# Two sets of score matmuls change places in the attention steps of a fused audio-tower kernel

### Which function is being tuned?

```python
q, k, v = split(x @ Wqkv.T + bqkv, 3)          # 8 heads of 16
attn = softmax(einsum('bhqd,bhkd->bhqk', q * scale, k))
ctx  = einsum('bhqk,bhkd->bhqd', attn, v)
x    = layernorm(x + ctx @ Wo.T + bo)          # then W1, gelu, W2, gelu, layernorm
```

### What was edited?

In the loop over the steps of a turn, TensorE issues `scores_by_key` of the present step first and `score_max` of the next step second. Before it was the other way round. Nothing else differs: instructions, buffers and semaphores are the same, as is the first attention of the first four sequences (`first`), which has a loop of its own with `scores_by_key` ahead.

```diff
                 for i, (qq, unit, b, step) in enumerate(steps):
+                    scores_by_key(qq, unit, b, step)
                     if i + 1 < len(steps):
                         score_max(*steps[i + 1])
-                    scores_by_key(qq, unit, b, step)
                     subtract_max(qq, unit, b, step)
```

### What does the profiler show before the change?

One profiled execution on the slowest core, in us unless ns is written; L12 is line 12 of the kernel. 1 busy time (PEld: TensorE's weight loads), 2 busy tenths in 40 slices (PEclk: granted clock), 3 DMA queues, 4 the chain that ended last, 5 costly groups with the idle time before them and its releaser, 6 DMA issues.

```text
span 973.6 us, 22183 instructions; the slowest of 8 cores (965.7 to 973.6 us)
## 1 busy us (share of the span) xinstructions
PE 820.7 (84%) x7688; PEld 555.5 (57%) x7688; DVE 649.0 (67%) x2270; ACT 598.1 (61%) x1102; POOL 448.1 (46%) x643
## 2 busy tenths in 40 slices
PE   5975656888989998889889998889889998886896
PEld 2432434676665556676765466766755576775343
DVE  2443234887874678997765688878746789876266
ACT  2432136688756567787665667888565677875442
POOL 0002023777752245787541347777521457775011
PEclk9995677999999999999899999999899999999798
DMA  4793104424220033243300223342200333340000
GB/s 119 180 290 111 48 1 123 111 77 125 69 65 1 15 98 84 78 109 90 106 1 1 67 68 101 87 124 70 65 1 17 87 94 88 100 124 2 1 0 11
DMA packets 70790, 73.16 MB, mean 75 GB/s; under 512 B 8199, under 2 KB 67607, under 8 KB 70423
## 3 DMA queue, kind: packets, MB, share of 16 engines
q1 hardware_dynamic: 70391, 71.61, 27.4%
q10 hardware_dynamic: 288, 0.14, 0.1%
HBM read 16.45 MB, written 0.99 MB: 18 GB/s over the span
## 4 chain that ended last, share of the span: by engine, by line
PE 40%; POOL 20%; DVE 17%; issue 13%; ACT 5%; DMA 2%; SPq 1%; DVEq 0%; POOLq 0%; ACTq 0%
PE psum L778 10%; PE psum L727 10%; POOL ctx_raw L1404 5%; PE psum L404 5%; DVE neg_max L1085 3%; POOL h1T L1409 3%; POOL xbo L1453 3%; PE psum L510 3%; PE psum L491 3%; DVE sums L1099 2%; POOL rstd L1385 2%; DVE st L1060 2%; PE psum L557 2%; DVE ctx_raw L1093 2%; PE psum L505 1%
## 5 line engine op out<-in xcount | busy, mean ns | idle before, releaser
L1085 DVE TENSOR_REDUCE neg_max<-psum 121x8 bf16<-121x968 f32 x144 | 166.8, 1159 | 40.3 <-PE psum L439 27.1
L1404 POOL TENSOR_TENSOR ctx_raw<-ctx_raw,recip 128x242 f32<-128x242 f32 x144 | 102.3, 711 | 174.9 <-ACT recip L828 174.9
L816 ACT ACTIVATE probs<-psum 121x968 f32<-121x968 f32 x144 | 139.4, 968 | 42.0 <-PE psum L466 41.9
L999 ACT ACTIVATE h1T<-psum,ecols 128x484 f32<-128x484 f32 x128 | 84.1, 664 | 90.3 <-PE psum L727 86.1
L1385 POOL TENSOR_TENSOR rstd<-veps,minus_half 121x4 f32<-121x4 f32 x64 | 64.6, 1010 | 151.5 <-DVE veps L1069 151.5
L778 PE MATMUL psum<-h1T,w 128*128 128x484 f32 x256 | 125.6, 578 | 2.9 <-ACT h1T L999 2.9
L439 PE MATMUL psum<-k_stack,q_stack 96*121 96x121 bf16 (+1 forms) x1152 | 95.0, 228 | 38.7 <-DVE neg_max L1085 24.7
L727 PE MATMUL psum<-x1T,w 128*128 128x484 f32 x256 | 126.3, 583 | 0.0
L823 ACT ACTIVATE log_sums<-sums 128x242 f32<-128x242 f32 x144 | 58.7, 408 | 109.2 <-DVE sums L1099 108.5
L439 PEld LDWEIGHTS psum<-k_stack,q_stack 96*121 96x121 bf16 (+1 forms) x1152 | 83.5, 141 | 71.8 <-DVE neg_max L1085 32.6
L828 ACT ACTIVATE recip<-log_sums,cols 128x121 f32<-128x121 f32 x288 | 98.4, 389 | 4.7
(11 more groups left out here) (142 smaller groups left out, 1430.4 us busy)
## 6 DMA issues: line engine op xcount, KB each, us to landing
q_stack<-q_part SPq DMA_DIRECT2D x216, 121.0 KB, 2.4
k_stack<-k_part SPq DMA_DIRECT2D x216, 121.0 KB, 2.4
x1T<-in_x SPq DMA_DIRECT2D x16, 468.8 KB, 5.7
w<-in_w SPq DMA_DIRECT2D x2, 2048.0 KB, 15.3
out<-acc SPq DMA_DIRECT2D x3, 242.0 KB
wo<-in_wo SPq DMA_DIRECT2D x1, 512.0 KB, 6.4
bo_rows<-in_bo_rows SPq DMA_DIRECT2D x1, 512.0 KB, 9.7
wq<-in_wq SPq DMA_DIRECT2D x1, 512.0 KB, 7.3
```

The source lines that it names most:

```text
L816: act.activation(probs[b % 2][0:T, :].rearrange("p (a c) -> p a c", a=2), psum[0:T, 2:4, 0:C], ACT.Exp, scale=MLA_SCALE if unit == 0 else ...
L1085: dve.tensor_reduce(neg_max[b % 2][0:T, :].rearrange("p (a h) -> p a h", a=2), psum[0:T, 0:2, 0:C].rearrange("p a (h k) -> p a h k", h=HG) ...
L1404: pool.tensor_tensor(raw[:, :], raw[:, :], recip[b % 2][:, :], ALU.mult).then_inc(scaled.sem, 1)
```

### How fast was the old version?

| | before |
|---|---|
| median of 3 runs | 971.62 us (970.62 to 973.48) |
| profiled execution, its own time | 975.62 us |
| span of the profiled core (cores: 965.7 to 973.6) | 973.6 us |
| TensorE busy | 820.7 us, 84% |
| VectorE busy | 649.0 us, 67% |
| ScalarE busy | 598.1 us, 61% |
| GpSimd busy | 448.1 us, 46% |
| chain that ended last, shares of the span | PE 40%, POOL 20%, DVE 17%, issue 13%, ACT 5% |

### Did it help?

The kernel now needs 1.2% more time.

The changed kernel takes 982 us: its ratio to the kernel before is 1.0117 (95% interval 1.0078 to 1.0155), that is 11.4 us on 971.1 us. The profiled execution took 985.7 us. Two further executions, with the cores of one die at a granted clock of about 0.79, took 1057 us; the kernel before has such executions too, and the ratio leaves them out. The change makes the kernel slower, as forecast, by almost three times the 4.0 us of the sum.

What follows compares the result with a forecast made beforehand. The prediction took TensorE as working nearly without a break in the attention stage, with no work added or removed. 6.8 + 3.2 - 6.0 = 4.0 us slower gave about 975.6 us, taken as 975 us, range 965 to 984.

Steps and rivals of the forecast that it cites:

- the sum: Attention stage: 6.8 us lost plus 3.2 us of delayed copies less 6.0 us won, 4.0 us slower, about 975.6 us.
- 6.0 us won: TensorE's 43 waits for the maxima: 0.14 us won in each, as the exponential ends that much before the maxima.
- 6.8 us lost: TensorE's 15 waits for the exponential ahead of the scores by key: each grows by 0.45 us.
- 3.2 us of delayed copies: VectorE's next maxima end 0.45 us later, so a copy waits 0.1 us, once in each of 32 units.
- TensorE's two waits would trade places: A 0.45 us score set moves ahead of the wait for the maxima, from ahead of the wait for the exponential.
- a later wait would absorb some of the change: After the attention stage's 4.0 us sum: a later wait takes up some, so 975 us in place of about 975.6.
- the net loss in the waits: TensorE's waits in the attention stage: 6.8 us lost for the exponential against 6.0 us won for the maxima.
- The strongest way to the other side: Exponential early in most of 43 waits for the maxima: 19.4 us won less 6.8 us lost, about 959 us.

### Why was the prediction right in direction, by luck, and too small?

**The main cause.** The forecast was 4.0 us slower, added up from waits of TensorE and VectorE: 6.0 us won, 6.8 us lost and 3.2 us of delayed copies. Measured are 11.4 us (ratio 1.0117), and they come from something that the sum has no term for. The swap lengthens a few idle stretches of TensorE, most of them from 1.34 to about 1.8 us, and behind them the granted clock falls from 1.0 to 0.5, the 1.2 GHz level, so that the following matmuls take nearly twice as long. Swapping only 8 of the 140 steps, in which no matmul waits for the exponential, made the kernel before 0.49% slower (4.8 us). Undoing the swap in these 8 steps brought the loss from 1.17% to 0.59%, and undoing it in 20 steps to 0.22%.

**What the swap does in such a step.** TensorE makes the scores by key while it would have waited for the maxima, and is through its step 0.44 us sooner. The next thing it needs, the context scaled by GpSimd for the output projection, comes no sooner: that projection starts 3.47 us behind the scores that had waited for the maxima, and it was 3.46 us before. The chain to it runs over VectorE's copy, ScalarE and GpSimd. So what is won ahead of the wait is more of wait (1.79 us against 1.34). That alone would cost nothing. But the output projection behind it then took 2.04 us in place of 1.11, with a mean granted clock of 0.57 over the 8 us around it, where it had been 1.00. Filling the stretch with a projection whose result nobody reads kept the clock at 1.00 there and made the changed kernel faster, from 1.17% to 0.51% of loss; the same filler in the kernel before moved nothing (ratio 0.9996).

The Trainium skill states, in "TensorE: Matmul & The Clock Gate", section "Part 1: The HAM clock gate", that TensorE's clock is let through at half rate unless the engine has lately been busy. The trace agrees: 0.57 behind the longer wait and 1.00 with the filler in it. The same page of the Trainium skill advises, in the section "Why this matters for your kernels", to leave no long idle gaps between bursts of matmuls. The gaps that it warns of are longer than those measured here, where the clock fell behind 1.79 us and did not behind 1.34 us at the same place; the measurement decides.

**Step by step.**

- That TensorE's two waits would trade places was right, and nearly in size. By the prediction's own working, 43 waits for the maxima are each up to 0.45 us shorter (19.4 us), of which 0.14 us is won and 0.31 us comes back as a wait for the exponential (13.3 us), and 15 older waits for the exponential grow by 0.45 us (6.8 us). So 19.4 us less stood against 20.1 us more, a loss of 0.8 us; measured are 21.5 us less (24.7 to 3.2) and 19.2 us more (7.5 to 26.7), a gain of 2.3 us. With the wait for the output projection the sum went from 63.0 to 56.7 us, so these waits don't explain a slower kernel.
- That VectorE's later maxima would delay the copy by 0.1 us in each of 32 units, 3.2 us in all, was too much. In the step that the estimate came from, the copy starts 1.28 us behind the start of the maxima's subtraction in both kernels, and over all 144 steps the copies start 1.3 us in sum later behind the matmuls that they read.
- That a later wait would absorb some of the change was right, and stopped short: the prediction took a longer wait as free. The missing term is the clock behind it. TensorE's 7688 matmuls were busy 835.9 us in place of 820.7, while its time without a matmul fell from 152.9 to 147.9 us.
- So the direction was luck: the net loss in the waits, by which the sum came out slower, did not come (they gained 2.3 us), and the clock made up for it and more. The time lay within the range of 965 to 984 us for a reason that the prediction doesn't name.
- The strongest way to the other side, 0.45 us given back in most of 43 steps, did not come: where the time was won, a wait for another engine took it back.

**What stays open.** The loss is unequal between cores that do the same work: 970.8 us at a mean clock of 0.943 and 983.8 us at 0.928 in one execution. The faster of these cores has five falls of the clock that the kernel before doesn't show, the slower one nine. Why a given stretch lets the clock fall on one core and not on another, and in one turn and not in another (with only 8 steps swapped it stayed at 1.00 behind 1.79 us in the first turn), the runs don't tell. The last 0.37 points of loss went when twelve further steps got the old order back. With these twelve still in the new order the traces show the clock falling in three of them: in two behind 1.74 us of idle ahead of a projection, on all cores in one and on three cores in the other, and in one, on all cores, behind 1.97 us of wait for the exponential, which was 0.88 us in the kernel before. So a lengthened wait for the exponential can cost time in the same way. No run separates the clock in these steps from the longer wait itself.

### What carries over to other kernels?

Moving work of an in-order engine from behind a wait to ahead of it helps only if what the engine needs next comes sooner too; look up who releases the next wait before counting the gain. On TensorE a gain that only lengthens the next wait can cost time, as it did here: compare busy time at an equal count of instructions and the granted clock by stretch before looking at waits. Where such a stretch could not be shortened, the order that left work for it was the better one here, and work that filled it took back part of the loss.

### What did the runs show of the hardware?

Added matmuls made a kernel faster: eight projections of about 1 us each, whose results nobody reads, took 0.66 points off the changed kernel's time, and none off the kernel before. And 0.45 us of idle were worth more than themselves: at the same place the clock stayed at 1.00 with 1.34 us of idle ahead of the output projection, and with 1.79 us it went to a mean of 0.57 over the 8 us around it in one kernel and of 0.79 in another. The length of the gap did not settle it alone: in the first turn the clock stayed at 1.00 behind 1.79 us too.
